# Window attention, an adder block, pooled attention and pixel attention on eight cores: work moved between engines, the gate stored by columns, pooled attention's two images side by side

**Profiler page.** The page is one execution under the profiler, slowest core; times in us unless marked ns, Lnnn a source line. Parts: engine busy times, 40 slices in busy tenths (PEclk is TensorE's granted clock), DMA queues, the critical chain, the costliest instruction groups (busy, mean ns, idle before and its releaser), DMA issues.

```text
span 158.8 us, 3434 instructions; the slowest of 8 cores (158.1 to 158.8 us)
## 1 busy us (share of the span) xinstructions
PE 151.4 (95%) x1353; PEld 96.3 (61%) x1353; DVE 125.7 (79%) x326; ACT 98.6 (62%) x225; POOL 24.8 (16%) x50
## 2 busy tenths in 40 slices
PE   6998999899999999999999999999999998999993
PEld 2676665466897897755664454355545445758772
DVE  1795778999698999848998995899999986143782
ACT  3888459643243343558698962899999984450270
POOL 6296060840000013000000000000000004500000
PEclk9999999999999999999999999999999999999999
DMA  4822886000000000000000000000000000000001
GB/s 107 223 62 71 173 241 237 2 4 0 4 0 0 4 0 0 0 0 4 2 0 4 0 0 0 4 2 0 0 4 2 0 0 4 0 2 0 0 0 66
DMA packets 2357, 4.86 MB, mean 31 GB/s; under 512 B 483, under 2 KB 1317, under 8 KB 2341
## 3 DMA queue, kind: packets, MB, share of 16 engines
q1 hardware_dynamic: 2063, 4.37, 10.2%
q10 hardware_dynamic: 278, 0.27, 0.5%
HBM read 4.32 MB, written 0.32 MB: 29 GB/s over the span
## 4 chain that ended last, share of the span: by engine, by line
PE 81%; DVE 13%; ACT 2%; issue 2%; POOL 0%; DVEq 0%; POOLq 0%
PE PB L1302 19%; PE PB L1292 15%; PE PB L1268 10%; PE PB L1430 4%; PE PB L1070 3%; DVE x L745 3%; DVE prob L860 2%; PE PB L1280 2%; PE PB L1334 2%; PE PB L1132 2%; PE PB L1472 2%; PE PB L1094 1%; PE PB L1262 1%; ACT prob L541 1%; PE PB L1479 1%
## 5 line engine op out<-in xcount | busy, mean ns | idle before, releaser
L943 DVE TENSOR_SCALAR prob<-t,adder_pack 128x512 f32<-128x512 f32 (+1 forms) x86 | 33.0, 462 | 0.1
L634 ACT ACTIVATE products<-PB,n3a 128x512 f32<-128x512 f32 x52 | 30.2, 886 | 0.6 <-DVE t L996 0.6
L1302 PE MATMUL PB<-prob,adder_pack 128*32 128x512 f32 x152 | 29.8, 596 | 0.0
L1302 PE MATMUL PB<-products,adder_pack 128*32 128x512 f32 x104 | 29.8, 601 | 0.0
L1292 PE MATMUL PB<-prob,adder_pack 128*32 128x256 f32 (+1 forms) x134 | 21.8, 491 | 0.0
L943 DVE TENSOR_SCALAR prob<-t2p,adder_pack 128x512 f32<-128x512 f32 (+1 forms) x57 | 19.8, 425 | 0.8 <-PE PB L1292 0.7
L1292 PE MATMUL PB<-products,adder_pack 128*32 128x256 f32 (+1 forms) x80 | 20.0, 489 | 0.0
L634 ACT ACTIVATE products<-t2p,n2a 128x512 f32<-128x512 f32 (+1 forms) x34 | 18.4, 623 | 2.4 <-DVE t2p L986 1.4
L1268 PE MATMUL PB<-x2p,ffw 128*128 128x256 f32 x72 | 17.4, 382 | 0.0
L1302 PEld LDWEIGHTS PB<-prob,adder_pack 128*32 128x32 f32 x152 | 12.8, 108 | 5.9 <-issue 2.1
L1268 PEld LDWEIGHTS PB<-x2p,ffw 128*128 128x128 f32 x72 | 13.1, 189 | 1.7
(11 more groups left out here) (279 smaller groups left out, 266.1 us busy)
## 6 DMA issues: line engine op xcount, KB each, us to landing
ffw<-in_dw SPq DMA_DIRECT2D x2, 576.0 KB, 7.3
late_pack<-in_late SPq DMA_DIRECT2D x1, 864.0 KB, 10.2
adder_pack<-in_adder SPq DMA_DIRECT2D x1, 407.5 KB, 8.6
attn_pack<-in_attn SPq DMA_DIRECT2D x1, 386.0 KB, 5.3
ffn_pack<-in_ffn SPq DMA_DIRECT2D x1, 320.0 KB, 3.8
depth_pack<-in_depth SPq DMA_DIRECT2D x1, 274.0 KB, 8.0
x_raw<-in_x SPq DMA_DIRECT2D x2, 128.0 KB, 2.7
pos_rows<-postab SPq DMA_DIRECT2D x1, 256.0 KB, 3.4
```

The costliest lines, as they stand in the source:

```text
L634: act.activation(slot[:, 0:PX] if len(src.shape) == 2 else slot, src, ACT.Abs, bias=bias, scale=0.5).then_inc(unit_act, 1)
L943: dve.tensor_scalar(slot[:, 0:PX] if len(src.shape) == 2 and src.shape[-1] == PX else slot, src, w, None, ALU.max).then_inc(unit_dve, 1)
L1302: ins = mm(PB[P1 * j:P1 * j + P1, 3], sel32[:, P1 - 1 - u % P1:2 * P1 - 1 - u % P1], slot, start=False, stop=False, tile_position=(0, P1 * ...
```

**Old kernel.**

- median of 3: 160.61 us (160.51 to 160.93)
- profiled execution, its time: 160.56 us
- its span on the slowest core: 158.8 us (cores 158.1 to 158.8)
- PE busy: 151.4 us, 95%
- VectorE (DVE) busy: 125.7 us, 79%
- ScalarE (ACT) busy: 98.6 us, 62%
- GpSimd (POOL) busy: 24.8 us, 16%
- granted PE clock: 0.999 or 1.0 on every core
- chain that ended last: PE 81%, DVE 13%, ACT 2%, issue 2%

**Task.**

```python
# block 0: local convolution, window attention with a learned position bias, feed-forward with norms
x = x + dwconv(x, lpu_w)                       # 3x3, each channel by itself
qn, kn = q / norm(q), k / norm(k)
tbl = hard_swish(table @ cpb_w1.T) @ cpb_w2.T  # table: 15 x 15 offsets
attn = qn @ kn * scale + 16 * sigmoid(tbl[rpi]) + mask
attn = softmax(attn, axis=1)                   # over the 16 heads
o = attn @ v
...
# block 1: three times shift_conv, adder_conv, bn
out = adder_conv(shift_conv(out, w3s), w3a)    # layer three, 1x1: -sum(abs(p - w))
out = bn(out, g3, b3, m3, v3)
return relu(out + x)
# block 2: pooled attention
py1 = relu(bn(conv1x1(x, q1_w, q1_b)))         # 64 channels
py2 = relu(bn(conv1x1(py1, q2_w, q2_b)))       # 32 channels
e1 = (p1_w @ (py1 @ x.T) + p1_b[:, None]).T
e2 = p1_w @ (py2 @ py1.T).T + p1_b[:, None]
energy = e1 @ e2
attention = softmax(max(energy) - energy, axis=-1)
out = gamma * (attention @ py2).reshape(x.shape) + x
out = relu(bn3(conv3x3(out, fus_w) + fus_b))
# block 3: attention between all 256 pixels
return x + conv1x1(attend(q, k, v), Wo, bo)
```

**Patch.**

- The gate is written by columns (15 x 15 transposed), so that the table products read slices of it; the copies to spans on ScalarE and GpSimd go. The mask comes in by two transfers on SyncE's queue instead of one on ScalarE's.
- Image 0's first local tap runs ahead of the gate on VectorE. Of image 1's nine taps the last two go from PE to VectorE, which adds them to PE's sum and writes x1; ScalarE no longer copies it. Six warming products instead of nine at the start.
- In window attention the head sums are added one unit at a time, image 0's reciprocal of them is exp(-ln) on ScalarE, image 1's exponentials go ahead of the scaling of the feed-forward weights, and the products that take off image 0's maximum go ahead of a position product. One weight preparation goes from GpSimd to ScalarE.
- Between layers two and three, the foldings come first and the small table products behind them. Image 1's relu ahead of layer three and the one behind it run on VectorE.
- In pooled attention image 0 has the lower and image 1 the upper 64 rows or columns of PE: weights are loaded twice over the partitions, the two images' products alternate, one relu makes py1 of both, one addition makes e_out of both, and the bias row of the mixing product is a product of its own. The product of the last block's value and output weights moves with them. The convolution's points are split 1, 4 and 7 instead of 2, 4 and 6.

```diff
 SECOND = (0, 2, 3, 1)
-SPANS_ACT = 5
+LOCAL_FIRST = 1
+LOCAL_PE = 7
...
 POINTS = 4
-POINT_ORDER, POINTS_AHEAD = (1, 2, 0, 3), (2, 6)
...
         ffw = sb("ffw", [C, len(DENSE[0]), TAPS, C])
-        narrow = sb("narrow", [C2, KX * C4 + C2])
...
-        head_sums = products[:].rearrange("p b t y x -> p b (t y x)")[:, :, 0:4 * PX].rearrange("p b (s n) -> p b s n", s=2)
-        spans = products[:].rearrange("p b t y x -> p (b t y x)")[:, 2 * PAIR + WT:2 * PAIR + WT + WS * SIDE * WS].rearrange("p (x k r) -> p x k r", x=WS, r=SIDE)
+        head_sums = products[:].rearrange("p b t y x -> p b (t y x)")[:, :, 0:2 * PX]
         mask_raw = products[:].rearrange("p b t y x -> p (b t y x)")[:, 0:2 * PAIR + WT]
...
         half_m2 = res[:, 0]
-        py1 = sb("py1", [C2 + 1, B, PX])
-        mix = sb("mix", [C2 + 1, C2 + C4])
+        py1 = sb("py1", [C, PX])
...
         py2 = sb("py2", [KX * C4, B, PH * PW + 4])
         tx = sb("tx", [C, B, 2, TXW])
...
 
-            return PB[0:C2, 4 * b + 3, PX:PX + EW]
...
         taps = [CENTRE] + [t for t in range(TAPS) if t != CENTRE]
-        DIAG_ACT = (1, 3, 5, 7)
...
 
-        def expand(eng, lo, hi):
-
-            base = gate[:, :]
-            return eng(spans[:, lo:hi], bass.AP(base.tensor, base.offset + lo, [list(base.ap[0]), [1, hi - lo], [1, WS], [SIDE, SIDE]]))
...
             sp.dma_start(tiles["attn"][:, :], dram["attn"]).then_inc(attn_in, 16)
+            for half in range(2):
...
-            sp.dma_start(narrow[:, :], dram["narrow"]).then_inc(narrow_in, 16)
+            both = dram["narrow"][:, :]
+            sp.dma_start(narrow[:, :], bass.AP(both.tensor, both.offset, [[0, B]] + [list(n) for n in both.ap])).then_inc(narrow_in, 16)
...
-            pool.wait_ge(gate_dve, 1)
-            expand(pool.tensor_copy, SPANS_ACT, WS).then_inc(spans_pool, 1)
             for t in (vbd, hid, a1x, t2p):
                 pool.memset(t[:], 0.0).then_inc(zeroed, 1)
-            pool.wait_ge(mask_in, 16)
+            pool.wait_ge(mask_in, 32)
...
+            pool.wait_ge(ready_act, 2)
             pool.wait_ge(sums_dve, 1)
-            centre(1)
             fuse(1)
...
-            pool.memset(py1[C2:C2 + 1], 1.0).then_inc(zeroed, 1)
-            pool.memset(mix[C2:C2 + 1, 0:C2], 0.0).then_inc(zeroed, 1)
-            pool.wait_ge(zeroed, 16)
+            pool.memset(mix_row[:, 0:C2], 0.0).then_inc(zeroed, 1)
+            pool.wait_ge(zeroed, 15)
...
-            act.wait_ge(gate_dve, 1)
-            expand(act.copy, 0, SPANS_ACT).then_inc(spans_act, 1)
...
-            act.wait_ge(lpu_pe, 1)
-            act.copy(x1[:, 1, 0:PX], PB[:, 7, 0:PX]).then_inc(x1_act, 1)
-            act.copy(x1[:, 1, PX:PX + SHIFT], PB[:, 7, 0:SHIFT]).then_inc(x1_act, 1)
...
+            act.wait_ge(dw_in[1], 16)
+            act.activation(ffw[:, 1, CENTRE], ffw[:, 1, CENTRE], ACT.Identity, bias=one).then_inc(ready_act, 1)
             act.wait_ge(ffn_in, 16)
             act.activation(wo_mean[:, :], wo, ACT.Copy, scale=1.0 / C)
             act.wait_ge(depth_in, 16)
             for m in range(HC):
-                act.activation(pw2m[:, m], pw2[:, m], ACT.Copy, scale=-1.0 / C, accum_out=pw2_mean[:, m:m + 1]).then_inc(pw2_act, 1)
-            act.wait_ge(pw2_act, HC)
+                own.mark(act.activation(pw2m[:, m], pw2[:, m], ACT.Copy, scale=-1.0 / C, accum_out=pw2_mean[:, m:m + 1]))
+            act.wait_ge(sums_dve, 1)
+            own.link(act.activation(rsum[:, 0], rsum[:, 0], ACT.Ln))
+            act.activation(rsum[:, 0], rsum[:, 0], ACT.Exp, scale=-1.0).then_inc(rsum_act, 1)
+            own.wait()
             for m in range(HC):
                 act.activation(pw2m[:, m], pw2[:, m], ACT.Identity, bias=pw2_mean[:, m:m + 1]).then_inc(pw2m_act, 1)
+            exps(1)
             act.wait_ge(pw2m_act, HC)
             act.activation(pw2c[:], pw2m[:], ACT.Copy, scale=col("srs"))
-            exps(1)
             act.wait_ge(b2_pe, 1)
             act.copy(y_bias, bank(0, 0)[:, NPX - 1:NPX]).then_inc(b2_act, 1)
             act.wait_ge(pv_pe, 2)
@@ -671,31 +659,27 @@
             act.wait_ge(t2_dve, 1)
             second_units(1, slice(None))
             second_units(None, slice(None))
-            for b in range(B):
-                act.wait_ge(fold2_pe, b + 1)
-                act.activation(a2[:, b], PB[0:P1, 5 + b, 0:PX], ACT.Relu, bias=bn(bn_bias, 1, 0, P1), scale=bn(bn_nscale, 1, 0, P1)).then_inc(a2_act, 1)
+            act.wait_ge(fold2_pe, 1)
+            act.activation(a2[:, 0], PB[0:P1, 5, 0:PX], ACT.Relu, bias=bn(bn_bias, 1, 0, P1), scale=bn(bn_nscale, 1, 0, P1)).then_inc(a2_act, 1)
             act.wait_ge(c3_pe, 1)
             act.copy(t3[:, 0:PX], PB[:, 0, 0:PX]).then_inc(t3_act, 1)
             act.wait_ge(halves_dve, 3)
             act.wait_ge(t3_dve, 1)
             for _, o, i in layer_units(3, SCALAR):
                 distance(PB[:, 0:B, 0:PX], n3a[:, o:o + 1], i)
-            for b in range(B):
-                act.wait_ge(sum3_dve, b + 1)
-                act.activation(x4[:, b], sum3[:, b], ACT.Relu, bias=bn(bn_bias, 2)).then_inc(x4_act, 1)
-
-
-            for b in range(B):
-                act.wait_ge(q1_pe, b + 1)
-                act.activation(py1[0:C2, b], PB[0:C2, 4 * b, 0:PX], ACT.Relu, bias=bn(bn_bias, 3, 0, C2), scale=bn(bn_scale, 3, 0, C2)).then_inc(py1_act, 1)
+            act.wait_ge(sum3_dve, 1)
...
-            act.wait_ge(energy_pe, 2)
-            act.activation(e_out[:, 1], energy(1), ACT.Identity, bias=col("p1b", 0, C2)).then_inc(eout_act, 1)
...
-                if t != CENTRE and t not in DIAG_ACT:
+                if t in taps[1:LOCAL_PE] and t not in DIAG_ACT:
                     dve.tensor_scalar(diag[:, t], ident, col("lpu", t), None, ALU.mult).then_inc(diag_dve, 1)
 
+
+            def local(b, some):
+                acc = rows(x1[:, b, 0:PX])
+                for k in some:
+                    tap = shifted(xp, b, taps[k])
+                    so_far = tap if k == 0 else rows(PB[:, 7, 0:PX]) if b and k == LOCAL_PE else acc
+                    own.link(dve.scalar_tensor_tensor(acc, tap, col("lpu", taps[k]), so_far, ALU.mult, ALU.add))
+                if TAPS - 1 in some:
+                    dve.tensor_copy(x1[:, b, PX:PX + SHIFT], x1[:, b, 0:SHIFT]).then_inc(x1_dve, 1)
+
+            dve.wait_ge(pad_pool, 2)
+            local(0, range(0, LOCAL_FIRST))
             dve.wait_ge(gate_pe, 1)
-            own.link(dve.tensor_scalar(gate[:, :], PB[:, 6, 0:CPB], 3.0, 0.0, ALU.add, ALU.max))
+            by_column = gate[:, :].rearrange("p (c r) -> p c r", c=SIDE)
+            offsets = PB[:, 6, 0:CPB].rearrange("p (r c) -> p c r", c=SIDE)
+            own.link(dve.tensor_scalar(by_column, offsets, 3.0, 0.0, ALU.add, ALU.max))
             own.link(dve.tensor_scalar(gate[:, :], gate[:, :], 6.0, 1.0 / 6.0, ALU.min, ALU.mult))
-            dve.tensor_tensor(gate[:, :], gate[:, :], PB[:, 6, 0:CPB], ALU.mult).then_inc(gate_dve, 1)
-
-            dve.wait_ge(pad_pool, 2)
-            acc = rows(x1[:, 0, 0:PX])
-            for k, t in enumerate(taps):
-                tap = shifted(xp, 0, t)
-                own.link(dve.scalar_tensor_tensor(acc, tap, col("lpu", t), acc if k else tap, ALU.mult, ALU.add))
-            dve.tensor_copy(x1[:, 0, PX:PX + SHIFT], x1[:, 0, 0:SHIFT]).then_inc(x1_dve, 1)
+            dve.tensor_tensor(by_column, by_column, offsets, ALU.mult).then_inc(gate_dve, 1)
+
+            local(0, range(LOCAL_FIRST, TAPS))
+            dve.wait_ge(lpu_pe, 1)
+            dve.wait_ge(pad_act, 1)
+            local(1, range(LOCAL_PE, TAPS))
...
-            def halves_third():
+            def third_inputs():
 
                 own.mark(dve.tensor_scalar(n3a[:, :], w3a, -0.5, None, ALU.mult))
-                own.link(dve.tensor_reduce(shift3_sum[:, :], raw2[0:P1, P1 + KX * P1:RAWW], AX.X, ALU.add))
+                own.mark(dve.tensor_reduce(shift3_sum[:, :], raw2[0:P1, P1 + KX * P1:RAWW], AX.X, ALU.add))
+                dve.wait_ge(fold2_pe, 2)
+                own.link(dve.tensor_scalar(a2[:, 1], PB[0:P1, 6, 0:PX], bn(bn_nscale, 1, 0, P1), bn(bn_bias, 1, 0, P1), ALU.mult, ALU.add))
+                dve.tensor_scalar(a2[:, 1], a2[:, 1], 0.0, None, ALU.max).then_inc(a2_dve, 1)
                 own.link(dve.tensor_scalar(half_t3[:, :], half32[0:P1], shift3_sum[:, :], None, ALU.mult))
                 dve.tensor_tensor(half_w3[:, :], half32, w3a, ALU.mult).then_inc(halves_dve, 1)
...
-            def row_sums(b, some=range(2)):
-
-                for s in some:
-                    dve.wait_ge(exp_act, RG * b + 2 * s + 2)
-                    by = prob[:, b].rearrange("k r p h i -> k r (p h i)")
-                    own.mark(dve.tensor_tensor(head_sums[:, b, s], by[:, 2 * s], by[:, 2 * s + 1], ALU.add))
+            def row_sums(b, some=range(1, RG)):
+
+                by = prob[:, b].rearrange("k r p h i -> k r (p h i)")
+                for r in some:
+                    dve.wait_ge(exp_act, RG * b + r + 1)
```

(170 more changed lines are left out.)

37 lines of the change are left out of this document (19 added, 18 removed).

**Forecast.** PE was taken to bind the start and pooled attention; VectorE, ScalarE and PE were full in layer three. 1.1 + 1.3 + 1.5 = 3.9 us, taken as 3.7: 160.61 - 3.7 = 156.9 us; no range, other side 161.3.

**Outcome.** New time over old: 1.0312, so slower.

The changed kernel took 165.33 us (median of 4, 164.66 to 170.34) against 160.68 us before (160.51 to 160.93). Over its five executions of 164.66 to 166.90 us, without the one of 170.34, the ratio is 1.0312, 95% interval 1.0241 to 1.0383. It is about 3% slower; 156.9 us was forecast.

A forecast was written before the change was run, and what follows sets the result against it.

The forecast's parts named there:

- let the first taps start 0.25 us earlier: Start: the first taps begin about 0.25 us earlier, added to PE waits of 0.30 and 0.55 us for 1.1 us.
- the strongest way to the other side: Slow PE through the start and half-array products not overlapping lose 1.5 us, added steps 0.5 more: 161.3 us; no chance given.
- counted 0 at this place: Border of layers two and three: earlier foldings (0.2 us) and relu off ScalarE against six table products and two VectorE steps: 0.
- 3.9 us saved: Whole kernel: start 1.1, window attention 1.3 and pooled attention 1.5 us saved, before 0.2 off for new waits.
- start, to the first exponential: Start: removed PE waits of 0.30 and 0.55 us plus taps 0.25 us earlier, 1.1 us saved.
- window attention, to image 1's first product with the values: Window attention: reciprocal off VectorE, an addition partly overlapping exponentials, maximum products ahead of a position product, 1.3 us saved.
- pooled attention to the end: Pooled attention: side-by-side products save 2.1 us, less 0.3 for warming and bias products and about 0.3 for waits: 1.5 net.
- The sum (0.87 + 0.3 + 0.2, that is 1.37, put as 1.3): Window attention: reciprocal off VectorE 0.87, last addition partly overlapping exponentials about 0.3, maximum products ahead of a position product 0.2 us.
- The four products that were to halve: Pooled attention: query, mixing, second query and energy products, side by side on PE, take about half, 2.1 us saved.
- warming and bias together had been put at 0.3: Pooled attention: the warming product and the bias products cost 0.3 us on PE, taken off the 2.1 us saved.
- The strongest rival: Same as the strongest way to the other side: 161.3 us, no chance given.

**Why the prediction was wrong.**

The main cause: on single cores PE ran at its lower clock level for 3 to 12 us, at three places where the change had taken warming products (products of zeros that keep PE at work) away from PE. The time is that of the slowest of eight cores, so one such core is enough. With the warming products put back at the start (6 to 9), at the border of layers two and three (2 more) and in window attention (2 more), and GpSimd's memsets behind the gate again, the changed kernel took 159.80 us instead of 165.33, and the spans of all eight cores in four executions agreed within 1.2 us.

**The step that failed: every term of the sum was worked out with PE at its full clock.** The prediction let the first taps start 0.25 us earlier for the three warming products fewer, set nothing down for the ones taken away at the border and in window attention, and named a PE that stays slow through the start only as the strongest way to the other side, with a time of 161.3 us. What each place cost:

- The start: with six products instead of nine, several cores came to the local taps at the low level. Their eight records took 3.78 us instead of 2.00, the table products 3.23 instead of 1.75, and the exponentials began up to 5.66 us later, of which 0.66 us stood ahead of the taps, for weights that landed later. The kernel before with only this edit took 164.25 us instead of 160.62, so the rest of the change isn't needed for it. The gain that was forecast is there too, on the cores that escape: with the memsets behind the gate, undisturbed cores ended at 156.7 to 157.1 us with six products and at 157.4 to 158.0 with nine. It is lost because the slowest core counts. It is a matter of chance for each core: waits of 0.8 us ahead of the taps led to either level. The Trainium skill, page "TensorE: Matmul & The Clock Gate", section "What's actually happening", has PE slow by default, with activity releasing it. With that rule the trace agrees: all cores' first products of zeros are at the low level (2.74 us for six) and later ones take half of that.
- The border of layers two and three: before, three warming products stood there, now one. With the start mended, one or two cores in each of four executions ended at about 162.0 us beside 157.7, with a mean clock of 0.968; in the profiled one the clock was 0.50 from 99 to 109 us. With two products of zeros in PE's 0.52 us wait the kernel took 160.47 us instead of 163.82. They delay nothing: from the start of layer two's last unit to the foldings it is 1.11 us without and 1.10 with them. This was the largest step, but it is less surely shown than the start's, as the two runs were on different chips. Nor does a run tell apart the two products taken away here and the new order, which puts the small products behind the foldings. The prediction counted 0 at this place and looked only at durations at full clock.
- Window attention: PE now has 1.39 us without work ahead of image 1's first product with the values, 0.38 before; the two warming products taken away had stood some 4 us earlier. Some cores had a clock of 0.50 from about 38 to 41.5 us. They cost about 1 us on such a core. With two warming products put back it was 159.80 us instead of 160.47, with none of 32 core spans at a lower clock instead of five of 80; four executions are too few to call this step shown.

Taken in this order, the start together with the memsets going from 165.33 to 163.82, the steps are 1.5, 3.4 and 0.7 us; as only the slowest core counts, another order would share them out differently.

**"3.9 us saved" was too much by 2.9 us even on a core at full clock.** Core 4 against the same core before, by the starts of stages in the chain of waits:

| stage | forecast | measured |
|---|---|---|
| start, to the first exponential | -1.1 | -0.70 |
| window attention, to image 1's first product with the values | -1.3 | +0.17 |
| from there to layer three's first unit on PE | 0 | +0.47 |
| layer three | 0 | 0 |
| pooled attention to the end | -1.5 | -0.92 |
| sum | -3.9 | -0.98 |

- The start: removing the copies also removed what GpSimd waited for. Its memset of vbd now ran at 4.91 us, and VectorE's two diagonals took 2.28 us instead of the 0.61 that they took with the memsets moved back, the gate's middle step 0.76 instead of 0.28. So the first taps, forecast 0.25 us earlier, started 0.61 us later (6.18 us on core 4, 5.57 before). With the nine warming products in place, moving the memsets back took the median core span from 158.7 to 157.7 us. The Trainium skill says of VectorE and GpSimd (page "SBUF — State Buffer", section "Who interferes with whom") that a tensor_scalar in a two-port mode and a GpSimd instruction exclude each other for a whole instruction, and that a two-input VectorE operation isn't held up by a GpSimd one that only writes. With these rules the trace agrees: the second diagonal took 1.94 us beside a memset of 1.80, and the local taps (scalar_tensor_tensor) kept their 0.5 us beside the later memsets. Only the first tap took 1.75 us; it started behind the held diagonal and ended with it.
- Window attention: the reciprocal (0.87 us) did leave VectorE and PE's product with the values ended 1.3 us earlier. But the change also put the copy of the output, which waits for that product, ahead of two of the three additions. VectorE then waited 0.53 us and had 1.48 us of additions behind the copy, where it had one addition of 0.68 before. So the additions that the old order did during PE's work ended up behind the copy. The sum (0.87 + 0.3 + 0.2, that is 1.37, put as 1.3) had priced each step by itself and didn't follow this order through; no run put the old order back.
- The border: the small products used to run while PE waited for the sums' copy. Behind the foldings they lie between them and the next product: from the end of PE's last unit of layer two to the shift product it is 2.64 us, 2.24 before.
- Pooled attention: the mechanism held, the size didn't. The four products that were to halve fell from 1.05 + 0.87 + 1.03 + 1.23 to 0.89 + 0.67 + 0.64 + 0.76 us (the third with its wait), 1.22 us and not 2.1. The product of the fine energies, which the sum left out, fell from 0.56 to 0.34. The separate bias products cost 0.61 us where warming and bias together had been put at 0.3. The query product gained least, probably because image 1's input comes from VectorE and is ready later (132.74 us against 132.50).

Right were the direction at the start (on a core at full clock) and in pooled attention, and that layer three wouldn't move. The strongest rival had the main mechanism, though at one place of three and much too small.

**What to carry to other kernels.**

A warming product isn't idle work to be trimmed: after taking one away or letting PE wait longer, look at the record lengths of every core at that place, in several executions, as one core in eight is enough and a single trace can miss it. Two products of zeros in a wait that PE had anyway delayed nothing here, and most likely bought the 3.4 us at the border. When a wait of an off-path engine falls away, ask what that engine will now do earlier, and beside what.

**What the runs showed of the hardware that was not expected.**

- Eight cores with the same program differ at the start by chance: with six warming products, four of eight had the taps in 3.75 us and four in 1.97, behind waits that overlap (0.73 to 0.95 us and 0.76 to 1.08).
- The granted clock in the records missed the slow start: mean clock 1.0 on spans of 162.5 us, in the kernel before with six warming products.
- PE's clock fell to 0.50 on one core behind a wait of 0.52 us, 1.05 us of foldings and 0.8 us of products with 1 to 32 columns, and took 10 us at full work to come back. Seven cores with the same records kept it.
- Beside a GpSimd memset of 1.80 us one VectorE instruction took 1.94 us; with the memset moved, two of them took 0.61 us together.
